# Moving layer-norm statistics, half of a one-hot build, a quarter of an edge scatter and the return of expert rows in a graph network kernel

## The edit

Five things are changed:

- `layernorm_T` can leave out its `bn_stats`; in six places the stage that feeds it makes them, tile by tile, behind the addition that completes the tile (`dense(..., with_stats=True)`, and the loop that adds the expert rows). A seventh place, `residual`, does the same for `add_ln_b`.
- Of each step of `dst_hot` VectorE compares the first four of eight groups, with the iota read from a PSUM copy. ScalarE makes the other four as Relu(1 - (iota - d)^2), by four Squares and one Relu.
- The first 10 of the 40 sets of edge records are scattered before the first `layernorm_T`.
- The expert rows are added in five steps of two tiles.
- `expert_products` gets a parameter `x_stats`, which no call sets.

```diff
-        def layernorm_T(src, dst, dstT, eps=1e-5, scale=None, bias=None, tokens=None, extra=None, row_squares=None):
+        def layernorm_T(src, dst, dstT, eps=1e-5, scale=None, bias=None, tokens=None, extra=None, row_squares=None,
+                        stats_done=False):
 
 
             root = rstd if row_squares is None else row_squares
@@ -548,9 +549,10 @@
                 def _(dve):
                     link = chain(dve, dve_chain)
                     if row_squares is None:
-                        for t in range(NT):
-                            last = dve.bn_stats(stats[:, t, :], src[:, t, :])
-                        link(last)
+                        if not stats_done:
+                            for t in range(NT):
+                                last = dve.bn_stats(stats[:, t, :], src[:, t, :])
+                            link(last)
...
+        EARLY = 10
+        scatter_edges(0, EARLY)(block)
         layernorm_T(x, xn, xT)
...
-        def dense(srcT, n, dst, k_blocks=KD, row=None, add=None, scale=None, add2=None):
+        def dense(srcT, n, dst, k_blocks=KD, row=None, add=None, scale=None, add2=None, with_stats=False):
 
             def evac(eng, u, b, link):
+                last = update(eng, u, b, link)
+                if not with_stats:
+                    return last
+                link(last)
+                return eng.bn_stats(stats[:, u, :], dst[:, u, :])
+
+            def update(eng, u, b, link):
...
+                squares = sbuf(c2, "dst_distance", [TP, 2, Q // 2, TP])
+                minus_d = sbuf(c2, "minus_d_one", [TP, EC])
...
-                with Stage("pool_hot", "dst_ready", "rank_ready", "product_taken", "step_done", "dve_chain", "counts_ready") as (
-                        block, pool_hot, dst_ready, rank_ready, product_taken, step_done, dve_chain, counts_ready):
+                with Stage("pool_hot", "iota_in", "minus_ready", "squared", "dst_half_ready", "dst_ready", "rank_ready", "product_taken", "step_done", "dve_chain", "counts_ready") as (
+                        block, pool_hot, iota_in, minus_ready, squared, dst_half_ready, dst_ready, rank_ready, product_taken, step_done, dve_chain, counts_ready):
...
-                                dst_hot[:, i % 2], iota_one[0:TP].rearrange("p (o n) -> p o n", o=1).to_broadcast([TP, Q, TP]),
-                                d_one[:].rearrange("p (q i) -> p q i", q=Q)[:, :, i:i + 1].to_broadcast([TP, Q, TP]),
+                                dst_hot[:, i % 2, 0:Q // 2],
+                                ps[0:TP, 6, 0:TP].rearrange("p (o n) -> p o n", o=1).to_broadcast([TP, Q // 2, TP]),
+                                d_one[:].rearrange("p (q i) -> p q i", q=Q)[:, 0:Q // 2, i:i + 1].to_broadcast([TP, Q // 2, TP]),
                                 ALU.is_equal).then_inc(dst_ready, 1)
+                        dve.tensor_scalar(minus_d[:], d_one[:], -1.0, None, ALU.mult).then_inc(minus_ready, 1)
+                        dve.wait_ge(iota_in, 1)
                         put_dst(0)
...
+                    @block.scalar
+                    def _(act):
+                        act.activation(ps[0:TP, 6, 0:TP], iota_one[0:TP], ACT.Copy).then_inc(iota_in, 1)
+                        act.wait_ge(minus_ready, 1)
+                        for i in range(STEPS):
+                            b = i % 2
+                            for q in range(Q // 2):
+                                col = (Q // 2 + q) * STEPS + i
+                                last = act.activation(squares[:, b, q], iota_one[0:TP], ACT.Square, bias=minus_d[:, col:col + 1])
+                            last.then_inc(squared, 1)
+                            act.wait_ge(squared, i + 1)
+                            if i >= 2:
+                                act.wait_ge(step_done, i - 1)
+                            act.activation(dst_hot[:, b, Q // 2:Q], squares[:, b], ACT.Relu, bias=ones[0:TP, 0:1],
+                                           scale=-1.0).then_inc(dst_half_ready, 1)
...
                             pe.wait_ge(dst_ready, i + 1)
+                            pe.wait_ge(dst_half_ready, i + 1)
...
-        scatter_edges(0, EC // SC)(block)
+        scatter_edges(EARLY, EC // SC - EARLY)(block)
...
+                                if x_stats and not more and j == SLOTS - 1:
+                                    eng.wait_ge(banks_free, per * i + u + 5)
+                                    eng.bn_stats(stats[:, t, :], x[:, t, :])
...
-                outs_in = [ctx.enter_context(nc.semaphore(f"expert_outs_in{h}")) for h in range(2)]
+                outs_in = [ctx.enter_context(nc.semaphore(f"expert_outs_in{h}")) for h in range(NT // 2)]
...
-                with Stage(pool=True) as (block,):
+                with Stage("x_ready", pool=True) as (block, x_ready):
                     @block.gpsimd
                     def _(pool):
                         for t in range(NT):
                             pool.indirect_dma_start(xn[:, t, :], None, slot_outs, bass.IndirectOffsetOnAxis(
-                                ap=row_of[:, t:t + 1], axis=0)).then_inc(outs_in[t // (NT // 2)], 16)
+                                ap=row_of[:, t:t + 1], axis=0)).then_inc(outs_in[t // 2], 16)
 
                     @block.vector
                     def _(dve):
                         for t in range(NT):
-                            if t % (NT // 2) == 0:
-                                dve.wait_ge(outs_in[t // (NT // 2)], 16 * (NT // 2))
+                            if t % 2 == 0:
+                                dve.wait_ge(outs_in[t // 2], 32)
                             dve.scalar_tensor_tensor(out=x[:, t, :], in0=xn[:, t, :], scalar=wt[:, t:t + 1], in1=x[:, t, :],
-                                                     op0=ALU.mult, op1=ALU.add)
+                                                     op0=ALU.mult, op1=ALU.add).then_inc(x_ready, 1)
+                            dve.wait_ge(x_ready, t + 1)
+                            dve.bn_stats(stats[:, t, :], x[:, t, :])
...
-            layernorm_T(x, xn, xT, tokens=xs)
+            layernorm_T(x, xn, xT, tokens=xs, stats_done=True)
...
-            dense(aT, first["L1_proj"], x, row="L1_mix_b", add=x)
+            dense(aT, first["L1_proj"], x, row="L1_mix_b", add=x, with_stats=True)
...
-        layernorm_T(x, xn, xT)
+        layernorm_T(x, xn, xT, stats_done=True)
...
-            dense(hT, n, x, k_blocks=2, row="L1_bs2", add=x, scale=0.5)
+            dense(hT, n, x, k_blocks=2, row="L1_bs2", add=x, scale=0.5, with_stats=True)
...
-        layernorm_T(x, xn, xT)
+        layernorm_T(x, xn, xT, stats_done=True)
...
-            dense(yT, first["L2_out"], x, row="L2_out_b", add=x, add2=xn)
-
-
-        layernorm_T(x, xn, xT)
+            dense(yT, first["L2_out"], x, row="L2_out_b", add=x, add2=xn, with_stats=True)
...
+        layernorm_T(x, xn, xT, stats_done=True)
...
-                return dve.tensor_tensor(res[:, t, :], res[:, t, :], b2_all[:], ALU.add)
+                link(dve.tensor_tensor(res[:, t, :], res[:, t, :], b2_all[:], ALU.add))
+                return dve.bn_stats(stats[:, t, :], res[:, t, :])
...
                     link = chain(dve, dve_chain)
-                    for t in range(NT):
-                        last = dve.bn_stats(stats[:, t, :], res[:, t, :])
-                    link(last)
...
-            dense(yT, first["L3_proj"], y, row="L3_proj_b", add=v)
-            layernorm_T(y, v, yT, 1e-3, COL0["L3_n2_g"], COL0["L3_n2_b"])
+            dense(yT, first["L3_proj"], y, row="L3_proj_b", add=v, with_stats=True)
+            layernorm_T(y, v, yT, 1e-3, COL0["L3_n2_g"], COL0["L3_n2_b"], stats_done=True)
...
-            dense(hT, first["L3_mlp2"], x, row="L3_mlp_b2", add=x, add2=y)
-
-
-
-
-
-        layernorm_T(x, xn, xT)
+            dense(hT, first["L3_mlp2"], x, row="L3_mlp_b2", add=x, add2=y, with_stats=True)
...
+        layernorm_T(x, xn, xT, stats_done=True)
```

More of the change, by code:

```diff
@@ L1497, in build, with expert_products @@
             c_xs.close()
-            def expert_products(n0, W, evac_on, evac, store=None, extra=None):
+            def expert_products(n0, W, evac_on, evac, store=None, extra=None, x_stats=False):
                 turns, per = NE // SLOTS, NT * SLOTS
```

## What the kernel has to compute

```python
def _layernorm(x, axis=-1, eps=1e-05):
    m = jnp.mean(x, axis=axis, keepdims=True)
    v = jnp.var(x, axis=axis, keepdims=True)
    return (x - m) / jnp.sqrt(v + eps)

def _scatter_add(tgt, idx, src, axis=0):
    return tgt.at[idx].add(src)

# inputs of the graph layers
x            (1250, 512) f32
src, dst     (40000,) i32, edges sorted by dst
edge_type_8  (40000,) i32
edge_weight1 (40000, 1) f32
```

## Baseline

| | |
|---|---|
| median of 3 runs | 4441.99 us (4435.47 to 4442.91) |
| profiled execution, its own time | 4442.47 us |
| its span | 4440.7 us |
| mean granted TensorE clock | 0.839 |
| busy: PE, DVE, ACT, POOL | 3251.6, 2173.6, 1279.3, 1566.3 us |
| chain that ended last: PE, POOL, DVE, DMA, issue, ACT | 46%, 15%, 11%, 10%, 8%, 5% |
| of it POOL edge_table L772, pair_hot L1191, kind_hot L1194 | 8%, 2%, 1% |
| L1302 ACT, 125x128 f16 x320 | mean 388 ns |

### One profiled run, no edit

How to read it: one execution, slowest core, us unless ns; L and a number is a source line. 1 busy time by engine, 2 the same in 40 slices (tenths; PEclk the granted TensorE clock), 3 DMA queues, 4 the chain that set the end, 5 groups by cost and what they waited for, 6 DMA issues and landing times.

```text
span 4440.7 us, 47449 instructions
## 1 busy us (share of the span) xinstructions
PE 3251.6 (73%) x15176; PEld 1863.0 (42%) x15176; DVE 2173.6 (49%) x3713; ACT 1279.3 (29%) x2651; POOL 1566.3 (35%) x1444
## 2 busy tenths in 40 slices
PE   1856997698860468779888877768744789659994
PEld 1533543354440235545454422224522465436662
DVE  6389988734447153345420165552453212536663
ACT  1301875401110213223212200005111331427772
POOL 1068004477777167773025077750010000020002
PEclk9955995598875779879988899998877898869997
DMA  2000001111112411000136377761031000036664
GB/s 72 1 6 1 1 1 57 52 46 22 23 23 51 140 40 29 20 20 29 38 116 207 135 205 205 205 163 38 10 105 57 5 29 5 0 103 227 225 217 147
DMA packets 189280, 341.73 MB, mean 77 GB/s; under 512 B 48389, under 2 KB 68857, under 8 KB 188743
## 3 DMA queue, kind: packets, MB, share of 16 engines
q1 hardware_dynamic: 99015, 183.61, 12.2%
q0 software_dynamic: 73632, 124.17, 10.8%
q10 hardware_dynamic: 16480, 31.95, 2.0%
HBM read 270.43 MB, written 68.76 MB: 76 GB/s over the span
## 4 chain that ended last, share of the span: by engine, by line
PE 46%; POOL 15%; DVE 11%; DMA 10%; issue 8%; ACT 5%; SPq 2%; DVEq 2%; ACTq 1%; POOLq 0%; PEldq 0%; PEld 0%
PE ps L330 16%; PE ps L339 9%; POOL edge_table L772 8%; PE ps L1321 5%; DMA gathered<-rel_table,index_stage 4%; PE ps L2634 4%; DMA rel_table<-rel_out 3%; POOL pair_hot L1191 2%; PE ps L2137 2%; PE ps L1381 2%; PE ps L2357 1%; DVE stats L552 1%; POOL kind_hot L1194 1%; PE ps L326 1%; PE ps L1446 1%
## 5 line engine op out<-in xcount | busy, mean ns | idle before, releaser
L330 PE MATMUL ps<-weights_split,xT 128*125 128x512 f16 (+1 forms) x2280 | 509.7, 384 | 46.1 <-ACT rel_out L2150 32.6
L772 POOL DMA_INDIRECT edge_table<-record_stage,slot_stage x320 | 401.5, 1255 | 121.9 <-issue 86.3
L2137 PE MATMUL ps<-gathered,weighted_hot 128*125 128x512 f32 x672 | 330.2, 615 | 123.5 <-DMA gathered<-rel_table,index_stage 112.0
L330 PEld LDWEIGHTS ps<-weights_split,xT 128*125 128x125 f16 x2280 | 312.7, 142 | 231.2 <-issue 47.0
L2085 POOL DMA_INDIRECT gathered<-rel_table,index_stage x336 | 327.4, 974 | 211.9 <-DVE index_stage L2094 148.5
L980 POOL DMA_INDIRECT count_stage<-count_table,row_stage x336 | 338.8, 1008 | 126.4 <-issue 92.8
L148 DVE TENSOR_TENSOR weights_split<-weights_in,weights_split 128x2048 f16<-128x2048 f32 (+1 forms) x55 | 124.7, 2279 | 350.1 <-ACT weights_split L135 350.1
L339 PE MATMUL ps<-xT,weights_split 128*128 128x417 f16 (+1 forms) x1296 | 242.3, 350 | 27.3 <-DVEq L269 12.5
L2137 PEld LDWEIGHTS ps<-gathered,weighted_hot 128*125 128x125 f32 x672 | 113.6, 188 | 339.9 <-DVE weighted_hot L2102 164.9
L1321 PE MATMUL ps<-chunk_hot,lane_field 125*128 125x416 f16 x1280 | 229.3, 342 | 18.2 <-DVE lane_field L1293 18.2
L2542 POOL DMA_INDIRECT rel_table<-xn,place x20 | 23.9, 1193 | 619.3 <-DVEq L269 613.5
(11 more groups left out here) (526 smaller groups left out, 5880.4 us busy)
## 6 DMA issues: line engine op xcount, KB each, us to landing
weights_in<-in_L_ffn_we SPq DMA_DIRECT2D x68, 1024.0 KB, 5.6
rel_table<-rel_out ACTq DMA_DIRECT2D x80, 250.0 KB
weight_sums<-weight_rows SPq DMA_DIRECT2D x10, 1220.7 KB
weight_parts<-weight_sums POOLq DMA_DIRECT2D x10, 1220.7 KB
weights_in<-in_L_ffn_W SPq DMA_DIRECT2D x18, 512.0 KB, 4.6
group_rows<-rel_table SPq DMA_DIRECT2D x17, 512.0 KB, 5.9
pick_table<-group_out ACTq DMA_DIRECT2D x17, 512.0 KB, 5.5
weights_in<-in_L_ffn_experts SPq DMA_DIRECT2D x8, 1024.0 KB, 5.6
```

The source lines that it names most:

```text
L330: last = pe.matmul(dst, srcT[:, a, k, tile_of(t)], w[:, b, k, :], start=start, stop=stop and k == k_blocks - 1 and a == 1)
L772: pool.indirect_dma_start(edge_table, bass.IndirectOffsetOnAxis(ap=slot_stage[:, b, j:j + 1], axis=0), record_stage[:, b, j, :], None).the ...
L2137: last = pe.matmul(bank(s), hot[:, s, j, :], got[:, s, j, :], start=j == 0, stop=j == GJ - 1)
```

## Timing with the edit

Faster: a run takes 1.7% less time than it did.

The changed kernel takes 4364.99 us (median of 4 runs, 4358.52 to 4367.79) against 4439.86 us for the kernel before, run beside it: ratio 0.9827, 95% interval [0.9814, 0.9841]. It is 1.7% faster.

The account below looks back on a forecast made before the run. The kernel was taken as a chain of stages, each saving counted on its own stage: 27, 19 and 38 us sum to 84 us, 4358 us; with 3 us kept back 4361 us, range 4335 to 4393 us.

Parts of the forecast that it names:

- 27 us for the one-hot stage: One-hot stage, 40 steps: halving VectorE's one-hot and using ScalarE cuts a step from 3.69 to 3.0 us, 27 us off.
- 19 us for the scatter: Edge scatter: of about 135 us moved early only the end counts; VectorE's top-k and places then bind, 19 us off.
- 38 us for the statistics: Layer norms: seven bn_stats batches move behind additions where TensorE sets the pace, about 5.4 us each, 38 us off.
- 3 us held back: Whole kernel: 3 us kept back for early scatters that disturb the attention stages and for a lower granted clock.
- the 2.4 us put down for it: One-hot stage: ScalarE's four squares of about 0.39 us and a wider Relu fit in 2.4 us a step.
- the way to end slower: One-hot stage: ScalarE needs 5.4 us a step, adding 68 us against 57 us saved, about 4453 us; slower given 0.03.
- The disturbance of the attention beside the early sets: Attention stages: early scatters might disturb them; covered, together with a lower granted clock, by 3 us kept back.

## Afterwards

### Why the forecast was right, and where its terms were off

The forecast was 4361 us and the changed kernel took 4365 us, 1.7% less than before. The sum behind it was 27 us for the one-hot stage, 19 us for the scatter and 38 us for the statistics, less 3 us held back. The stages gave 30, 18 and 28 us. The first two terms held in size and mechanism; the third was 10 us too large, and that the total came within 4 us is partly luck: 3 us more from the one-hot stage and the 3 us held back covered 6 us of it. The four runs of the changed kernel alone span 9 us.

**The main cause: the one-hot stage, 30 us.** The forecast said that GpSimd and VectorE are both full there and exclude each other while VectorE compares 1000 columns, and that a step would fall from 3.69 to 3.0 us. It fell to 2.93 us. GpSimd's pair product takes 1.55 us in place of 2.50 us, and VectorE's compare 0.68 us in place of 1.43 us. With all eight groups back on VectorE, reading the iota from SBUF, the stage was 30.4 us longer and the pair product 2.50 us again, and the kernel took 4387 us.

That they hinder each other hangs on the place of one operand: with VectorE at half width but reading the iota from SBUF the pair product was 1.99 us, the step 3.17 us and the stage 11.1 us longer. The Trainium skill, page SBUF — State Buffer, section "Who interferes with whom", says that a VectorE instruction with two SBUF inputs contends with a GpSimd instruction that reads SBUF, and one with at most one SBUF input, outside the two-port modes, does not. The trace agrees: with two SBUF inputs beside it the pair product took 1.99 us, with one 1.55 us.

The forecast read the 1.55 us of before as GpSimd working alone. It was not alone: that product began 0.10 us ahead of VectorE's first compare, which then took 2.50 us:

```profile
260.01 2.50 DVE L1204 TENSOR_TENSOR dst_hot<-iota_ch,d_one 125x1000 f16<-125x1000 f16 x1 [0.38 <-ACTq L269]
```

In the later steps the compare began first, by 0.34 us, took 1.43 us, and the pair product took 2.50 us. So the instruction that began second was the one stretched, and the forecast's 1.55 us for an unhindered product stands all the same.

About 19 of the 30 us come with halving the width, and about 11 us more with the PSUM copy on top. This is the split in that order; the copy at full width was not run. What it would give alone is open, since VectorE was full too: in the kernel before it had these two drains twice a step, beside its compare of 1.43 us:

```profile
319.93 0.56 DVE L1214 TENSOR_TENSOR rank_product<-ps,pair_hot 125x400 f32<-125x400 f32 x1
320.53 0.57 DVE L1218 TENSOR_REDUCE pos<-rank_product 125x4 f32<-125x400 f32 x1
```

That is 3.69 us of VectorE, the whole step. After the change VectorE's 2.94 us are the step, above GpSimd's 1.55 + 1.26 = 2.81 us; with the half-width compare reading the iota from SBUF it was GpSimd's 1.99 + 1.26 = 3.25 us, which overlap by 0.08 us in the profile, that set it. ScalarE's part, four squares in 1.25 us and a Relu of 0.71 us, 2.0 us in all, fitted in the step, below the 2.4 us put down for it; the way to end slower, 5.4 us of ScalarE a step, did not come.

**The early scatter, 18 us.** The forecast was that of some 135 us of scatter moved to the front only about 19 us count, since VectorE's top-k and the places behind it then bind. Before, the token scatter began at 1439.5 us behind the edge scatter; with it moved, GpSimd waited 114 us for VectorE instead. From the picks to the first expert product the time fell from 78.2 to 60.1 us. With no set early that stretch was 78.3 us again and the kernel, by its ratio to the kernel before, 19 us slower; with two sets early (27 us of GpSimd) instead of ten the stretch was 60.2 us and the ratio 0.9827, that of ten. Eight of the ten sets buy nothing. The disturbance of the attention beside the early sets, for which the forecast held time back, is not seen: 141.0 us with ten sets, 140.1 us in the kernel before.

**The statistics, 28 us where 38 us were forecast.** The step that failed is that all seven batches move behind additions where TensorE sets the pace and so give 5.4 us each. Six of the 10 us lie in `residual`, the rest in the five `dense` stages.

- `residual` gave nothing. TensorE did not set the pace there, neither before nor after. Before, with no statistics among them, VectorE's two additions of a tile came every 1.67 us while GpSimd worked beside them, against 1.51 us of TensorE's six passes. The second addition, which reads both operands from SBUF, took 1.04 us beside GpSimd and 0.69 us once GpSimd was done; the first, which reads PSUM, took 0.68 us all along. That is the pattern of the one-hot stage again, read from the rows and not isolated by a run. The first row is GpSimd's, four additions up to 3316.15 us:

```profile
3309.41 6.74 POOL L2304 TENSOR_TENSOR x<-x,lnb_all 125x512 f32<-125x512 f32 x4
...
3314.95 0.68 DVE L2297 TENSOR_TENSOR res<-ps,xn 125x512 f32<-125x512 f32 x1
3315.66 1.04 DVE L2298 TENSOR_TENSOR res<-res,b_all 125x512 f32<-125x512 f32 x1
...
3317.33 0.69 DVE L2298 TENSOR_TENSOR res<-res,b_all 125x512 f32<-125x512 f32 x1
```

  In the changed kernel one tile looks like this:

```profile
3243.07 0.67 DVE L2334 TENSOR_TENSOR res<-ps,xn 125x512 f32<-125x512 f32 x1
...
3243.21 1.51 PE L330 MATMUL ps<-merged_split,h2T 128*125 128x512 f16 x6 [0.54 <-DVE stats L2336]
3243.78 0.69 DVE L2335 TENSOR_TENSOR res<-res,b_all 125x512 f32<-125x512 f32 x1
3244.50 0.69 DVE L2336 BATCH_NORM_STATS2 stats<-res 125x6 f32<-125x512 f32 x1
3245.11 0.67 DVE L2334 TENSOR_TENSOR res<-ps,xn 125x512 f32<-125x512 f32 x1
```

  A tile takes 2.04 us of VectorE against 1.51 us of TensorE, which waits for `stats`. The moved bn_stats only changed places on the same engine: from the first addition to the first normalization 24.7 us against 24.2 us before, and 23.5 us with this batch alone put back.

- In the five `dense` stages TensorE's idle time in front of the norm fell by 5.1 to 5.2 us each, close to the size put down, but two of the five ran their own products longer than before. In the last one they took 32.3 us in all six kernels with its statistics moved, and 30.6 us in the kernel before and with all statistics put back; the granted clock was 0.93 over the 42 us around them after and 0.94 over the 45 us before. In the first one they took 33.4 us against 32.3 us before, and that is not the move: other kernels with the statistics moved took 30.6 us and 32.2 or 32.3 us there.

The move may also cost something outside its stages, which is not in the 28 us. The third block's attention, from its first transposition to the first product of its output `dense`, has no edit in it. It took 159.4 us before and 159.2 us with all statistics put back, at a granted clock of 0.90, and 161.1 to 164.2 us in the six kernels in which the batches ahead of it are moved, at 0.86 to 0.90. The stretch and its length, busy time and instructions of PE, PEld, DVE, ACT and POOL, granted clock, DMA share and GB/s, first with all statistics put back, then with them moved and two sets scattered early:

```profile
2937.40:3096.60 159.20, 126.57 (x644) 80.08 (x644) 55.87 (x114) 78.58 (x152) 0.00 (x0) 0.90 0.10 34
```

```profile
2917.10:3078.20 161.10, 128.65 (x644) 81.72 (x644) 56.12 (x114) 78.79 (x152) 0.00 (x0) 0.88 0.10 33
```

The same 644 products are busy 2 us longer. That the shorter pauses of the moved batches cause this fits the lengths of this stretch and of the last `dense` in all eight profiles, but not those of the first `dense`; the cause stays open.

With all seven batches put back the kernel took 4385.7 us, 21 to 25 us more than with them moved, and between the two profiles the seven stages account for 25.6 us. Against the kernel before they show 28 us, of which about 1 us is put down to the expert rows that are added in five steps: that stretch took 86.6 us before and 85.6 us with the seven batches put back and the five steps kept.

**What stays open** is the spread between kernels outside the changed stages. Between the same products, with no difference between the two kernels there, the last block's graph layer and attention took 274.2 us at a granted clock of 0.91 with only the `residual` batch put back, and 282.2 us at 0.88 in the changed kernel. A whole-kernel difference of less than about 8 us, such as the 7 us in the ratio by which the former beat the latter, can't be put down to an edit by its time alone.

### What to carry to other kernels

Move work behind another engine's work only where the receiving engine has room per tile: read the pitch of both engines in the feeding stage, with the work added. Here VectorE's 2.04 us against TensorE's 1.51 us meant no gain.

Where VectorE and GpSimd run side by side, look for an instruction of one engine that is longer beside the other's than elsewhere (2.50 against 1.55 us, 1.04 against 0.69 us). A PSUM copy of one small operand removed this for GpSimd at no cost to VectorE's compare, but it pays only where the hindered engine sets the pace: here that was shown with VectorE's width halved.

When one engine's long job is moved out of the way, size the gain by what the next engine in line is ready for: 18 us of 135 us here, and two sets did the work of ten.

### What the runs showed of the hardware that was not expected

VectorE's 500-wide compare took 0.68 us whether its iota came as float16 from SBUF or as float32 from PSUM, so the copy cost VectorE nothing; only GpSimd's time beside it changed (1.99 against 1.55 us).

Which engine paid in the one-hot stage went by who began first: GpSimd's product 0.34 us behind the compare took 2.50 us, and the compare 0.10 us behind GpSimd's product took 2.50 us. The stretch lies inside the instruction's duration, not in idle time before it.

And the granted clock over the same 1101 products was 0.88 in the profile of one kernel and 0.91 in that of another, with 8 us between them, though the edit lay elsewhere.
